# Scatters of edge records: 150 of them paced by the moves of the first sort, the others broken up by two waited one-row memsets after every third

**Trace summary.** One profiled execution on the slowest core, in us unless ns is written; L12 is line 12 of the kernel. 1 busy time (PEld: TensorE's weight loads), 2 busy tenths in 40 slices (PEclk: granted clock), 3 DMA queues, 4 the chain that ended last, 5 costly groups with the idle time before them and its releaser, 6 DMA issues.

```text
span 5641.8 us, 74245 instructions
## 1 busy us (share of the span) xinstructions
PE 3893.5 (69%) x19152; PEld 2563.7 (45%) x19152; DVE 3225.1 (57%) x8314; ACT 2676.4 (47%) x8902; POOL 2550.5 (45%) x2689
## 2 busy tenths in 40 slices
PE   3177788882243899997866666667899974665665
PEld 1023565661232444445744444444556543444454
DVE  4178466651324789987666777774333344555653
ACT  3065366661121788885433655564333324555522
POOL 5702555555434777760524555542000036666334
PEclk7588799885576899998988888888999986777778
DMA  3001322240222333341244555551000013333334
GB/s 111 11 11 40 83 76 76 76 78 10 63 87 68 85 85 88 90 84 65 71 128 143 143 144 145 144 143 53 1 12 12 15 57 83 88 89 87 47 108 129
DMA packets 278820, 441.37 MB, mean 78 GB/s; under 512 B 114083, under 2 KB 192781, under 8 KB 278157
## 3 DMA queue, kind: packets, MB, share of 16 engines
q0 software_dynamic: 124624, 331.70, 23.2%
q1 hardware_dynamic: 147230, 98.37, 6.0%
q10 hardware_dynamic: 6560, 6.55, 0.4%
HBM read 368.84 MB, written 67.60 MB: 77 GB/s over the span
## 4 chain that ended last, share of the span: by engine, by line
PE 44%; DVE 17%; another core or an unknown queue 17%; issue 11%; ACT 7%; DMA 2%; DVEq 2%; POOL 1%; ACTq 0%; SPq 0%; POOLq 0%
PE PB L3163 6%; PE PB L2005 5%; PE PB L726 4%; PE PB L2539 4%; PE PB L1076 4%; PE PB L3147 3%; ACT XNT L2623 3%; PE PB L2015 2%; DVE bigt L705 2%; PE PB L1085 1%; PE PB L1571 1%; PE PB L1559 1%; PE PB L2027 1%; PE PB L2022 1%
## 5 line engine op out<-in xcount | busy, mean ns | idle before, releaser
L2539 PE MATMUL PB<-XNT 128*128 128x260 f32 x1760 | 631.0, 495 | 168.6 <-DVE bigt L2511 90.8
L1020 POOL DMA_INDIRECT bigt<-HTAB,bigt x440 | 420.2, 955 | 554.8 <-DMA HTAB<-bigt 231.6
L726 PE MATMUL PB<-bigt 128*128 128x440 f16 x1564 | 392.6, 372 | 286.8 <-ACT bigt L717 123.1
L717 ACT ACTIVATE bigt<-bigt 128x128 f16<-128x128 f16 x1214 | 382.7, 389 | 400.8 <-remote 213.0
L2657 POOL DMA_INDIRECT bigt<-ZTAB,DO x440 | 456.6, 1038 | 227.1 <-issue 111.9
L1977 POOL DMA_INDIRECT bigt<-YTAB,bigt x440 | 475.9, 1082 | 176.1 <-issue 127.7
L705 DVE TENSOR_SCALAR bigt<-PB,bigt 128x440 f16<-128x440 bf16 x782 | 313.7, 437 | 345.5 <-remote 187.5
L2539 PEld LDWEIGHTS PB<-XNT 128*128 128x128 f32 x1760 | 384.7, 241 | 251.8 <-issue 141.9
L359 POOL DMA_INDIRECT RECS<-bigt x391 | 379.0, 969 | 155.4 <-issue 118.9
L2623 ACT ACTIVATE XNT<-bigt 128x65 f32<-128x65 f32 x1768 | 446.3, 336 | 0.0
L2005 PE MATMUL PB<-bigt 128*128 128x512 f32 x880 | 405.4, 603 | 3.0 <-DVE bigt L2197 3.0
(11 more groups left out here) (490 smaller groups left out, 9386.1 us busy)
## 6 DMA issues: line engine op xcount, KB each, us to landing
bigt<-YTAB,bigt POOLq DMA_INDIRECT x552
bigt<-SRT SPq DMA_DIRECT2D x56, 128.0 KB
OUTS<-bigt SPq DMA_DIRECT2D x56, 128.0 KB
SRT<-bigt SPq DMA_DIRECT2D x11, 640.0 KB, 9.8
bigt<-HTAB,bigt POOLq DMA_INDIRECT x440
bigt<-ZTAB,DO POOLq DMA_INDIRECT x440
KVTAB<-bigt SPq DMA_DIRECT2D x25, 258.0 KB, 2.3
YTAB<-bigt SPq DMA_DIRECT2D x10, 640.0 KB, 10.3
```

The lines of the kernel that those rows point to most:

```text
L717: m = e.activation(self.L[:, c % self.RB, k, :], self.lanes[:, b % 2, j, :], ACT.Copy, scale=self.N2[:, c, k:k + 1])
L726: m = e.matmul(PB[self.acc[k]][:, 0:self.chunks], self.L[:, c % self.RB, k, :], self.R[:, c % self.RB, :], start=(c == 0), stop=(c == EC - 1))
L1020: e.indirect_dma_start(out=Gt[:, g % GB, j, :], out_offset=None, in_=HTAB, in_offset=bass.IndirectOffsetOnAxis(ap=SO[:, g * G + j:g * G + ...
L2539: m = e.matmul(self.PV[n % len(self.PV)], self.OH[:, g % self.MB, j, :], self.msg[:, g % self.MB, j, :], start=(k == 0), stop=(k == self.H ...
```

**Old kernel.**

- median of 3 runs: 5627.28 us (5613.48 to 5653.24)
- the profiled execution, its span: 5643.58 us, 5641.8 us
- busy: PE, PEld, DVE: 3893.5 us (69%), 2563.7 us (45%), 3225.1 us (57%)
- busy: ACT, POOL: 2676.4 us (47%), 2550.5 us (45%)
- record scatters, line 359: x391, 379.0 us busy
- mean granted TensorE clock: 0.822 of full speed

**Computes.**

```python
x = x + L0_gnn(layernorm(x), edge_index, W, a)          # edge softmax-like weights, segment sum by src
x = x + L0_ffn(layernorm(x), ...)                       # 32 experts
x = x + L1_gnn(layernorm(x), edge_attr_8, edge_attr_4, ..., edge_index)   # reads the attributes of each edge
    # w = MLP(edge_attr_8); messages from w, edge_attr_4 and x[dst]
    # ns = segment_sum(mid_s, src); nv = segment_sum(mid_v, src)
x = x + L1_ffn(...); x = x + L2_gnn(...); x = x + L2_ffn(...); x = x + L3_gnn(...); x = x + L3_ffn(...)
```

**Patch.** The first batch holds 150 scatters instead of 185, and each of them first waits for a mark of the first sort: scatter c waits until VectorE has made row 13c/5 of the 391. In the later calls (78, 85 and then all that are left, which is 78 in place of 43) GpSimd executes a new function behind every third scatter: two memsets of one row of a constant tile that nobody reads any more, each followed by a wait for that memset's own mark. Nothing else differs, and the data written are the same.

```diff
+        def rest(e):
+
+            for _ in range(2):
+                e.memset(iotai[0:1, :].bitcast(FP), 0.0).then_inc(Q.up(), 1)
+                e.wait_ge(*Q.now())
+
...
         def attr_scatters(e, n):
...
                 e.indirect_dma_start(
                     out=RECS, out_offset=bass.IndirectOffsetOnAxis(ap=APOS[:, c:c + 1].bitcast(U32), axis=0),
                     in_=ATTR[:, piece % 2, k, :], in_offset=None).then_inc(recs_out[piece % 2].sem, 16)
+                if n > 1 and c % 3 == 2:
+                    rest(e)
                 recs_next[0] = c + 1
...
                 e.wait_ge(*sort_s.placed.last)
-                attr_scatters(e, 185)
+                for c in range(150):
+                    e.wait_ge(*sort_s.rows_made.at(min(EC - 1, 13 * c // 5)))
+                    attr_scatters(e, 1)
```

**Outcome.** Change in run time: -4.0%.

The changed kernel takes 5401.5 us (median of 4 runs, 5373.91 to 5434.85) against 5636.39 us for the kernel before in the same comparison: a ratio of 0.9598, 95% interval 0.9564 to 0.9632, so about 235 us less. The profiled execution of the changed kernel spans 5378.5 us, at the fast end of its runs, so the trace shows 263.3 us less than the trace of before where the medians show 235.

The account below looks back on a forecast made before the run. It took GpSimd's unbroken trains of record scatters to bound the kernel; -200 (sort) - 80 - 80 (first expert layer) + 30 (second graph layer) = -330 us gave 5300 us, 8 times in 10 between 5210 and 5440.

Parts of the forecast that it names:

- An unbroken train holds the others up: Whole kernel: while GpSimd issues record scatters without a break, the other engines almost stop; VectorE issues 78 instructions from 60 to 295 us.
- The sort saves about 200 us: First sort: VectorE's 606 instructions take 258 us at the open rate against 460, with 150 scatters (192 us) fitting beside them.
- A wait between the DMAs lifts the hold-up: All scatter batches: a wait between indirect DMAs ends the blockade, for paced scatters and rests alike, as read from the gathers.
- The first expert layer loses 80 us ahead of its scatters of rows and 80 us behind them: First expert layer: stretches of 105 and 110 us each hold some 25 us of open work; about 80 us come off each.
- The second graph layer loses about 30 us: Second graph layer: 78 scatters instead of 43 (100 us) plus 26 rests (13 us) delay the first read by about 30 us.
- The slower way, each scatter blocking by itself: Scatters block despite waits: sort gains 45 us, rests cost 2 us each, second graph layer +90; near 5700 us, slower 0.02.

**Why the prediction was right in its direction and range, and 101.5 us too low.**

The main cause of the measured gain is that GpSimd no longer issues its indirect DMAs without a pause while the first sort moves its columns. Before, 185 record scatters followed each other every 1.28 us, the marks by which TensorE tells the others that a move is done came only every 5.6 us, and VectorE was busy for 33.56 of 235 us. With each of 150 scatters waiting for the sort to get on, the marks come every 0.59 us, VectorE is busy for 236.55 of 240 us, and the first gather of the edge loop comes at 302.4 us instead of 522.8. With the pacing alone, and no pairs of memsets (rests) between the later scatters, the kernel took 0.9669 of the time before (interval 0.9635 to 0.9702); the whole change took 0.9598 (0.9564 to 0.9632).

- **An unbroken train holds the others up, and this bounds the kernel in the sort: right.** It is not the number of scatters: with 150 of them behind waits that were already met, at the old distance of 1.28 us, the first gather came at 477.9 us, so 35 fewer scatters give 44.9 of the 220 us.
- **The sort saves about 200 us: right, 220.4.** The rate of the sort without scatters beside it was taken from a stretch that also held its ramp; the work took 302.4 - 60 = 242 us, not 258.
- **A wait between the DMAs lifts the hold-up, for pacing and rests alike: wrong, and the step that failed.** I read it from the gathers of the edge loop, which stand in unbroken runs with pauses of about 4 us between them. A wait ahead of each scatter that was already met left VectorE at 31.48 of 190 us. What counts is that GpSimd leaves time between its DMAs. The doses: at 1.28 us from start to start VectorE was busy for 31.48 of 190 us; at 1.43 us (a rest behind every third) 120.32 of 215; at 1.79 us (a rest behind each, no marks) 236.80 of 240. The rests of the change belong to the middle one, so they lift only a part.
- **The first expert layer loses 80 us ahead of its scatters of rows and 80 us behind them: wrong, 47.8 and 6.3.** Together 106 us fewer than forecast, as much as the whole miss; the smaller differences (20 us more from the sort, 20 from a loop that varies between runs, 28 by which the profiled execution is faster against its before than the medians are) nearly cancel. In the second one each block of rows goes through a chain of handoffs between TensorE, ScalarE and VectorE. ScalarE started on a matmul's result 31 us after its end under the unbroken train and still 15 to 18 us after it with a rest behind every third scatter, where 0.14 us is the rule without scatters; the rests also stretched the batch from 107.4 to 121.3 us. With a rest behind every scatter the two steps fell from 205.0 and 207.5 us to 139.3 and 152.2, and the ratio to 0.9459: 121 of the 160 us were there to be had by another dose, and in both steps it was then GpSimd's own longer batch that ended last.
- **The second graph layer loses about 30 us: right, 32.2.** Its first read of the records moved from 88 to 121 us behind the start of the batch, by 78 scatters in place of 43. A rest was put at 0.5 us; it lengthened the batches by 0.43 to 0.50 us each.
- **The slower way, each scatter blocking by itself: ruled out** by the 236.55 of 240 us beside 151 of GpSimd's instructions. Its time did not add up either: -45 and +90 us give 5672 us, with its 2 us for each of the 54 rests ahead of the last batch 5780, not 5700.

Three theories of the hold-up itself can be told apart. That it is a wait for writes to HBM falls: 150 gathers of the same size at 1.26 us gave a first gather at 478.6 us and VectorE 29.07 of 190 us. That VectorE and GpSimd contend for a port does not cover it: in the expert layer ScalarE started 30.9 us after the end of the matmuls whose result it evicts, a handoff in which VectorE has no part and which took 0.14 us once the train had ended, and VectorE's row instruction took 428 to 449 ns in the whole trace of before, under the train as without it. The Trainium skill, "SBUF — State Buffer", section "Who interferes with whom", says that only the port pair shared by VectorE and GpSimd contends, and that TensorE and ScalarE have ports of their own. That agrees with the unchanged length of the instructions; by this rule alone ScalarE would have gone on, and it did not, so the measurement decides that something besides a port is at work.

What stays is that signals come late, and the traces say which, in the sort and the expert layer: those of TensorE. While GpSimd makes indirect DMAs without a pause, the marks of finished matmuls are raised one every 5.60 us in the sort, for scatters and for gathers; with rests behind every third scatter of the first batch it is one every 1.40 us, and with a rest behind each one every 0.58 us, as without scatters. The marks of VectorE and ScalarE that the traces hold came 0.01 us behind their instructions there, and TensorE started 0.15 us after ScalarE's end; in the layer norm beside the last batch some of VectorE's were late as well, by 0.6 to 4.1 us. The end of a matmul is modelled in the trace, so matmuls that really finish late would look the same as marks that are held back. By which path GpSimd's DMAs hold them back, no run here shows.

The gathers of the edge loop stand in runs of about eight at the same 1.26 us and TensorE is busy for 40.79 of 50 us beside them. That pauses of about 4 us lie between these runs (4.51 us ahead of one at 1113.32) fits the theory of distance, but was not tried by itself. The hold-up is not wholly absent there: from 1110 to 1200 us 56 of 119 marks of TensorE came more than 0.5 us late, one of them 5.3 us.

**What to carry to other kernels.**

When every engine goes quiet at once, with "remote" or "issue" as the reason, look at what GpSimd does at that time: a train of indirect DMAs at its highest rate can cost the other engines nearly all of their time, though no dependence is written down. Spread such DMAs over a stage that is long enough, or space them out (1.8 us apart cost VectorE nothing in the sort here, 1.4 us half of its time, 1.3 us nearly all of it), and measure the dose before counting on it. A wait that is already met is no pause. Ask which handoffs are late: here it was mostly those from TensorE, and the same dose did less in a stage with several of them in a row: a rest behind every third scatter gave VectorE half of its time in the sort and the batch of 85 only 6.3 us.

**What the runs showed of the hardware that was not expected.**

- Indirect DMAs of 128 rows of 48 bytes, one every 1.26 to 1.28 us, leave TensorE, VectorE and ScalarE idle for some 5 us ahead of most of their instructions in the sort without lengthening one, for gathers and scatters alike, at a DMA share of only 0.05 to 0.07.
- In the sort it is TensorE's marks that are late: one every 5.60 us under such a train, against 0.58 us without; those of VectorE and ScalarE come 0.01 us behind their instructions in both.
- Two memsets of one row, each waited for, take 0.45 us and a gap of 0.28 us; put behind each scatter they brought the batch of 85 in the expert layer from 93 matmuls in 122 us (a pair behind every third) to 448 in 122 us.
- A longer batch can end a stage sooner: in the second graph layer 78 scatters with a rest behind every third gave a step of 112.7 to 122.6 us in four kernels, the same 78 without rests 133.9 us; with a rest behind each it was 136.1 us.
